# Six down blocks of a routed feed-forward layer in half-precision parts, with the stage borders moved

**Profiler page.** One profiled execution on the slowest core, in us unless ns is written; L12 is line 12 of the kernel. 1 busy time (PEld: TensorE's weight loads), 2 busy tenths in 40 slices (PEclk: granted clock), 3 DMA queues, 4 the chain that ended last, 5 costly groups with the idle time before them and its releaser, 6 DMA issues.

```text
span 293.7 us, 7124 instructions
## 1 busy us (share of the span) xinstructions
PE 273.8 (93%) x2299; PEld 212.9 (72%) x2299; DVE 232.3 (79%) x886; ACT 207.5 (71%) x492; POOL 146.5 (50%) x271
## 2 busy tenths in 40 slices
PE   8687999999999999999999999999999999999680
PEld 7464668778878777777877787787788787867370
DVE  0777878979797979889797979789797879798341
ACT  2444584868787796968687786968687777968552
POOL 2022372837374563827283654738273755646432
PEclk9997999999999999999999999999999999999797
DMA  4611111030212112040302121030302110001001
GB/s 104 195 62 37 36 39 36 3 108 2 76 36 71 38 31 80 0 110 0 102 9 75 36 60 52 2 109 1 109 1 74 37 38 1 28 12 36 2 19 53
DMA packets 20676, 14.09 MB, mean 48 GB/s; under 512 B 1440, under 2 KB 18336, under 8 KB 20640
## 3 DMA queue, kind: packets, MB, share of 16 engines
q1 hardware_dynamic: 20208, 13.25, 15.8%
q10 hardware_dynamic: 432, 0.39, 0.4%
HBM read 9.45 MB, written 4.19 MB: 46 GB/s over the span
## 4 chain that ended last, share of the span: by engine, by line
PE 77%; ACT 5%; DVE 4%; issue 3%; POOL 2%; ACTq 0%; POOLq 0%; DVEq 0%
PE bank_h L1107 19%; PE bank_y L1124 13%; PE bank_o L1063 11%; PE bank_y L1118 10%; PE bank_s L1050 9%; PE bank_a L1026 4%; PE bank_b L1090 3%; PE bank_b L1040 2%; PE bank_a L1040 2%; PE bank_o L1070 2%; PE bank_b L1081 1%; ACT r_parts L489 1%; PE bank_s L1052 1%; ACT z_out L472 1%; DVE g_sb L715 1%
## 5 line engine op out<-in xcount | busy, mean ns | idle before, releaser
L1107 PE MATMUL bank_h<-x1T,up_parts 128*128 128x512 f16 x276 | 73.5, 385 | 1.0 <-DVE g_sb L715 0.9
L295 POOL TENSOR_TENSOR r_parts<-r,r_parts 128x512 f16<-128x512 f32 x48 | 55.0, 1159 | 13.5 <-ACT r_parts L489 13.5
L715 DVE SCALAR_TENSOR_TENSOR g_sb<-bank_h,rootT 128x512 f32<-128x512 f32 x60 | 41.2, 689 | 11.0 <-PE bank_h L1107 10.6
L1124 PEld LDWEIGHTS bank_y<-down_unit,r 128*128 128x128 f32 x384 | 45.3, 192 | 4.3 <-issue 4.0
L1124 PE MATMUL bank_y<-down_unit,r 128*128 128x128 f32 x384 | 48.4, 277 | 0.0
L1050 PE MATMUL bank_s<-xT,wT 128*128 128x512 f32 (+3 forms) x120 | 43.8, 448 | 0.0
L1063 PEld LDWEIGHTS bank_o<-vn,probsT 128*128 128x128 f32 x320 | 38.0, 192 | 6.2 <-issue 5.5
L487 ACT ACTIVATE r<-g_sb 128x512 f32<-128x512 f32 x48 | 29.9, 624 | 17.0 <-PE bank_y L1124 11.5
L1118 PE MATMUL bank_y<-down_parts,r_parts 128*128 128x128 f16 x576 | 39.7, 219 | 0.0
L1107 PEld LDWEIGHTS bank_h<-x1T,up_parts 128*128 128x128 f16 x276 | 25.9, 99 | 18.0 <-issue 1.7
L1118 PEld LDWEIGHTS bank_y<-down_parts,r_parts 128*128 128x128 f16 x576 | 34.2, 98 | 6.1 <-POOL r_parts L295 0.8
(11 more groups left out here) (127 smaller groups left out, 482.3 us busy)
## 6 DMA issues: line engine op xcount, KB each, us to landing
x_sb<-X SPq DMA_DIRECT2D x16, 256.0 KB, 2.8
out<-z_out SPq DMA_DIRECT2D x16, 256.0 KB, 2.4
xT<-XT SPq DMA_DIRECT2D x15, 256.0 KB, 3.0
up_sb<-up SPq DMA_DIRECT2D x1, 384.0 KB, 3.5
down_sb<-down SPq DMA_DIRECT2D x1, 384.0 KB, 4.2
xT<-XT ACTq DMA_DIRECT2D x1, 256.0 KB, 3.4
wk_sb<-Wk ACTq DMA_DIRECT2D x1, 64.0 KB, 1.9
wq_sb<-Wq SPq DMA_DIRECT2D x1, 64.0 KB, 2.2
```

The lines of the kernel that those rows point to most:

```text
L295: pool.tensor_tensor(r2_parts[i % NSLOT][:, LO], r2[b % 3][:], r2_parts[i % NSLOT][:, HI], ALU.subtract)\
L715: dve.scalar_tensor_tensor(out=g_sb[b % 2][:], in0=up_bank(q, b)[:], scalar=0.0, in1=rootT[:], op0=ALU.max, op1=ALU.mult).then_inc(g_set, 1)
L1107: last = pe.matmul(up_bank(q, b)[:], up_parts[:, w, b], x1T[q.par][:, x], start=(n == 0), stop=(n == 2))
L1124: last = pe.matmul(bank_y[:, t * E:(t + 1) * E], r2[b % 3][:, t * P:(t + 1) * P], down_unit[:, WHOLE.index(b)], start=(b == 0 and t == 0), ...
```

**Timings so far.**

| What | Value |
|---|---|
| Time, median of 3 | 297.0 us (296.22 to 297.01) |
| The profiled execution's own time, its span | 295.47 us, 293.7 us |
| TensorE busy | 273.8 us (93%) |
| VectorE busy | 232.3 us (79%) |
| ScalarE busy | 207.5 us (71%) |
| GpSimd busy | 146.5 us (50%) |
| Mean granted TensorE clock | 0.981 |
| Chain of waits that ended last | TensorE 77%, ScalarE 5%, VectorE 4%, GpSimd 2% |
| One step: from one expert sum `z_sb` (L795) to the next, 149.74 to 166.07 us | 16.33 us |

**Reference program.**

```python
x = _layernorm(x + attention(x))                      # softmax over axis=-2
topk_idx, topk_w = _route(x2d, gate_weight, gate_bias)
cw = jnp.zeros((T, E), x.dtype).at[jnp.arange(T)[:, None], topk_idx].add(topk_w)
h = jnp.einsum('th,eih->tei', x, up_weights)
r = jnp.maximum(h, 0.0)
r2 = r * r
routed = jnp.einsum('tei,ehi,te->th', r2, down_weights, cw)
sh = jnp.maximum(x @ shared_up_weight.T, 0.0)
shared = sh * sh @ shared_down_weight.T
x = _layernorm(x + routed + shared)
```

**Patch.** All six down blocks are split into half-precision parts, so the second square, the subtraction on GpSimd and the twelve half-precision products are now done for blocks 3 to 5 too. Three slots hold the parts, so block b waits for the down product of block b - 3. In each engine's order the border of the step moves: up blocks 4 and 5 and down blocks 1 and 2 of a sequence go to the next step on TensorE, with their gating on VectorE, and the routing weight and its root go to the end of the step before on GpSimd. The last sequence's normalised output is made in two halves, one on ScalarE and one on VectorE, and stored in two. `neg_mean` follows `rstd` on GpSimd. The orders written out for the first and last sequences move likewise and are left out here.

```diff
-SPLIT = (0, 1, 2)
+SPLIT = (0, 1, 2, 3, 4, 5)
...
+            def store_half(q, h):
+                after(sp, (z_half_set, z_set)[h], 1, 0 if h == 0 else q.k, 1)
+                sp.dma_start(tokens(out, q.k)[:, 2 * h:2 * h + 2], z_out[q.par][:, 2 * h:2 * h + 2]).then_inc(stored[q.par], 16)
+
+            for k in range(SEQ + 2):
                 if k >= 3:
                     store(s[k - 3])
                 if k + 2 < SEQ:
                     load(s[k + 2])
-            for par in range(2):
-                sp.wait_ge(stored[par], 16 * (SEQ // 2 + 1))
+            store_half(s[SEQ - 1], 1)
+            store_half(s[SEQ - 1], 0)
+            sp.wait_ge(stored[0], 16 * (SEQ // 2 + 1))
+            sp.wait_ge(stored[1], 16 * (SEQ // 2 + 2))
 
...
                 pool.tensor_tensor(var_eps[1][:], mean_var[1][:, :, 1], eps_ln[:], ALU.add).then_inc(z_scale, 1)
-                pool.tensor_scalar(neg_mean[:], mean_var[1][:, :, 0], -1.0, 0.0, ALU.mult, ALU.add).then_inc(z_scale, 1)
                 after(pool, z_scale, 4, q.k, 1)
                 pool.tensor_tensor(rstd[1][:], var_eps[1][:], minus_half[:], ALU.pow).then_inc(z_scale, 1)
+                pool.tensor_scalar(neg_mean[:], mean_var[1][:, :, 0], -1.0, 0.0, ALU.mult, ALU.add).then_inc(z_scale, 1)
                 after(pool, z_scale, 4, q.k, 3)
                 pool.tensor_tensor(z_shift[:], neg_mean[:], rstd[1][:], ALU.mult).then_inc(z_scale, 1)
...
             def step(A, B, C, D):
-                routing_weight(C)
-                root_of_weight(C)
-                low_part(C, 0)
                 low_part(C, 1)
                 z_rstd(D)
                 low_part(C, 2)
                 scale_values(A)
                 rank_differences(B)
+                low_part(C, 3)
+                low_part(C, 4)
                 y_rstd(A)
+                routing_weight(B)
+                low_part(C, 5)
+                root_of_weight(B)
+                low_part(B, 0)
...
+            def normalise_first_half(q):
+
+                after(act, z_scale, 4, q.k, 4)
+                after(act, stored[q.par], 16, q.half, 16)
+                for t in range(2):
+                    last = act.activation(z_out[q.par][:, t, :], z_sb[:, t, :], ACT.Identity, bias=z_shift[:, t:t + 1],
+                                          scale=rstd[1][:, t:t + 1])
+                last.then_inc(z_half_set, 1)
...
             def step(A, B, C, D):
-                gate_exponential(C)
-                square(D, 3)
                 keep_projection(A)
                 square(D, 4)
                 shared_relu(C, 0)
                 square(D, 5)
                 square(C, 0)
+                guess_root(C)
                 shared_relu(C, 1)
-                guess_root(C)
                 square(C, 1)
                 spread_root(C)
                 exponentials(A, 0)
+                exponentials(A, 1)
+                keep_rootT(C)
                 keep_x1T_high(B)
-                keep_rootT(C)
-                exponentials(A, 1)
                 square(C, 2)
                 exponentials(A, 2)
                 exponentials(A, 3)
+                gate_exponential(B)
+                square(C, 3)
                 normalise_z(D)
...
             normalise_z(s[SEQ - 2])
-            normalise_z(s[SEQ - 1])
+            normalise_first_half(s[SEQ - 1])
...
+            def normalise_second_half(q):
+
+                after(dve, z_scale, 4, q.k, 2)
+                after(dve, z_set, 1, q.k, 0)
+                after(dve, stored[q.par], 16, q.half, 16)
+                for t in range(2, NT):
+                    last = dve.tensor_scalar(z_out[q.par][:, t, :], z_sb[:, t, :], mean_var[1][:, t, 0:1], rstd[1][:, t:t + 1],
+                                             ALU.subtract, ALU.mult)
+                last.then_inc(z_set, 1)
+
             def step(A, B, C, D):
+                gated(D, 4)
+                gated(D, 5)
+                attended(B)
                 route_link(C, 8)
                 y_sums(B)
                 y_statistics(B)
@@ -807,23 +850,22 @@
                 route_end(C)
                 keep_values(A, 0)
                 key_max(A, 0)
+                key_max(A, 1)
                 normalise_y(B)
                 key_shift(A, 0)
+                keep_values(A, 1)
                 add_experts(D)
-                key_max(A, 1)
-                keep_values(A, 1)
+                key_shift(A, 1)
                 z_sums(D)
-                key_shift(A, 1)
                 z_statistics(D)
                 gated(C, 2)
                 key_max(A, 2)
+                key_max(A, 3)
+                key_shift(A, 2)
+                keep_x1T_low(B)
+                key_shift(A, 3)
                 gated(C, 3)
-                key_shift(A, 2)
-                key_max(A, 3)
-                key_shift(A, 3)
-                keep_x1T_low(B)
                 invert_sums(A)
-                gated(C, 4)
                 route_link(B, 0)
                 route_link(B, 1)
                 route_link(B, 2)
@@ -831,35 +873,33 @@
                 route_link(B, 4)
                 route_link(B, 5)
                 route_link(B, 6)
-                gated(C, 5)
-                attended(A)
-
+
...
             def step(A, B, C, D):
                 project(A)
+                gate_logits(C)
+                down_block(D, 1)
+                up_block(D, 4)
+                up_block(D, 5)
                 attend(B)
+                values(A, 0)
+                down_block(D, 2)
                 up_block(C, 0)
+                scores(A, 0)
+                down_block(D, 3)
+                scores(A, 1)
                 up_block(C, 1)
-                values(A, 0)
-                down_block(D, 3)
-                scores(A, 0)
                 down_block(D, 4)
+                values(A, 1)
                 down_block(D, 5)
-                scores(A, 1)
-                values(A, 1)
+                up_block(C, 2)
+                up_block(C, 3)
+                turn_root(C)
                 turn_x1(B)
-                up_block(C, 2)
-                turn_root(C)
-                up_block(C, 3)
                 scores(A, 2)
+                scores(A, 3)
                 down_block(C, 0)
-                scores(A, 3)
-                up_block(C, 4)
-                down_block(C, 1)
-                up_block(C, 5)
-                gate_logits(B)
-                down_block(C, 2)
-
+
...
```

More of the change, by code:

```diff
@@ L173, in layer_program @@
         z_sum, z_bn = sem("z_sum"), sem("z_bn")
-        z_stats, z_scale, z_set = sem("z_stats"), sem("z_scale"), sem("z_set")
+        z_half_set, z_stats, z_scale, z_set = sem("z_half_set"), sem("z_stats"), sem("z_scale"), sem("z_set")
         GATE_PARTS, PARTS = 9, 11
@@ L252, in store @@
                 sp.dma_start(tokens(out, q.k), z_out[q.par][:]).then_inc(stored[q.par], 16)
-            for k in range(SEQ + 3):
+            def store_half(q, h):
+                after(sp, (z_half_set, z_set)[h], 1, 0 if h == 0 else q.k, 1)
+                sp.dma_start(tokens(out, q.k)[:, 2 * h:2 * h + 2], z_out[q.par][:, 2 * h:2 * h + 2]).then_inc(stored[q.par], 16)
+            for k in range(SEQ + 2):
                 if k >= 3:
@@ L366, in _ @@
             scale_values(s[2])
+            low_part(s[0], 3)
             rank_differences(s[1])
+            low_part(s[0], 4)
             y_rstd(s[2])
             routing_weight(s[1])
+            low_part(s[0], 5)
             root_of_weight(s[1])
@@ L376, in _ @@
             rank_differences(s[2])
+            low_part(s[1], 3)
+            low_part(s[1], 4)
             y_rstd(s[3])
+            routing_weight(s[2])
+            low_part(s[1], 5)
+            root_of_weight(s[2])
+            low_part(s[2], 0)
             for k in range(4, SEQ):
                 step(s[k], s[k - 1], s[k - 2], s[k - 3])
-            routing_weight(s[SEQ - 2])
-            root_of_weight(s[SEQ - 2])
-            low_part(s[SEQ - 2], 0)
             low_part(s[SEQ - 2], 1)
+            low_part(s[SEQ - 2], 2)
             z_rstd(s[SEQ - 3])
-            low_part(s[SEQ - 2], 2)
+            low_part(s[SEQ - 2], 3)
             rank_differences(s[SEQ - 1])
+            low_part(s[SEQ - 2], 4)
             routing_weight(s[SEQ - 1])
+            low_part(s[SEQ - 2], 5)
             root_of_weight(s[SEQ - 1])
@@ L392, in _ @@
             low_part(s[SEQ - 1], 1)
+            z_rstd(s[SEQ - 2])
             low_part(s[SEQ - 1], 2)
-            z_rstd(s[SEQ - 2])
+            low_part(s[SEQ - 1], 3)
+            low_part(s[SEQ - 1], 4)
+            low_part(s[SEQ - 1], 5)
             z_rstd(s[SEQ - 1])
@@ L517, in _ @@
             exponentials(s[0], 1)
+            keep_projection(s[1])
             exponentials(s[0], 2)
             exponentials(s[0], 3)
-            keep_projection(s[1])
             high_parts()
@@ L529, in _ @@
             shared_relu(s[0], 0)
+            square(s[0], 0)
             shared_relu(s[0], 1)
-            square(s[0], 0)
```

(213 more changed lines are left out.)

2 lines of the change are left out of this document (removed).

**Estimate beforehand.** TensorE, busy for all 40.00 us from 140 to 180 us, was taken to bound the kernel. 297.0 - 11.0 + 2.4 = 288.4 us, with the two end terms cancelling; forecast 288 us, range 284 to 293.5.

**Outcome.** New time over old: 1.0176, so slower.

The changed kernel took 304.49 us in the median of six runs (300.96 to 306.83), the kernel before beside it 296.61 us (295.57 to 297.55). Three of the changed kernel's runs, the profiled one among them (306.83 us, span 305.0 us), are about 4.6 us longer at a lower mean granted clock (0.968 to 0.969, against 0.973 to 0.984; 0.74 from 20 to 40 us in the profile), so the comparison takes the other three (300.96, 302.09 and 302.24 us), the trace is read from 60 us on, and the table of the experiments gives no start for executions of that kind. By that comparison the ratio is 1.0176, 95% interval 1.0130 to 1.0221: about 5.5 us slower, where about 8.6 us faster was forecast.

The account below looks back on a forecast made before the run.

Parts of the forecast that it names:

- What a half-precision down block saves: On TensorE, 0.67 us against 0.90 per down block: 48 x 0.23 = 11.0 us off over 16 sequences.
- the allowance of 0.15 us per step for added latency: Each converted block reaches TensorE about 1.8 us later, mostly hidden; 0.15 us a step shows, 2.4 us in all.
- VectorE's work "near 13.7" us: In each step VectorE stays near 13.7 us, while ScalarE goes to 14.0 and GpSimd to 11.8; all still fit.
- The rivals: From two follow-ups: gate products or ScalarE's added squares set the step; or less GpSimd work helped. No chances given.
- That the end would come out even: At the run's end, about 1 us more for the last block cancels about 1 us saved by halving the last normalisation.
- The case that the prediction made against itself: One late subtraction reaches TensorE each step: about 1.0 us shows, 0.7 saved, step 0.3 us longer, about 301 us; slower 0.10.

**Why the prediction was wrong.**

**What a half-precision down block saves was right.** It was put at 0.67 us against 0.90, for three blocks in 16 sequences. In the changed kernel a block holds TensorE for 0.66 us. And with the rank comparison moved in VectorE's order, so that nothing but TensorE held the step, the step was 15.90 us: the 16.33 of before, less 0.69, plus 0.16 that the moved borders cost by themselves, makes 15.80. The last 0.10 us stay open.

**The step that failed is the allowance of 0.15 us per step for added latency, with VectorE's work "near 13.7" us.** The forecast added the new squares and subtractions to the engines that run them and found that all still fit: a step of 15.6 us, 15.8 with the allowance. But VectorE, to which nothing was added in the steps, went from 14.0 to 15.1 us per step over eleven whole steps (the 13.7 was taken from a stretch of 40 us, which is no whole number of steps), and the step went from 16.33 to 16.43 us. VectorE's rank comparison, two inputs in SBUF, took 1194 ns instead of 415, because GpSimd was subtracting for block 4 at that moment and the comparison ended only after it. The Trainium skill says in "SBUF — State Buffer", section "Who interferes with whom", that a VectorE instruction with two SBUF inputs contends with a GpSimd instruction that reads SBUF, and that whichever issues first keeps the other out until it ends. The trace agrees: the comparison ended 0.29 us after GpSimd's subtraction, and the gating, with one input in PSUM, stayed at 686 ns against 689.

**That wait is the main cause of the measured outcome.** It sits on a loop that closes once per step: gate products, attention, the sum, the comparison, statistics, routing weight and root on GpSimd, the first gating, the low part of x1, and the gate products again, 16.42 us a round. So TensorE's work got shorter and the step did not: 16.43 us instead of 15.8. With block 4's subtraction cut to a quarter of its columns the comparison took 460 ns, the step 15.89 us, and the kernel 293.94 us. With the whole computation, and the comparison moved behind the next statistics, it took 393 ns, the step was 15.90 us, and the kernel took 295.98 us, level with before (0.9982, 0.9948 to 1.0017) where the change had made it 1.8% slower. The rivals fell with it: GpSimd did as much work as in the changed kernel, and ScalarE's added squares were all there.

That the kernel without the wait is only level, and not 8.6 us faster, lies for the most part at its two ends. Between the fourth attention sum `y_sb` (VectorE adds the attention's output to its input, once per sequence) and the last, twelve steps, the kernel before took 195.55 us, the changed kernel 197.35, and 190.92 with the comparison moved: the wait costs 6.4 us there. The 4.6 us that are won without it go at the end and in the start.

**Two other ways through the loop were weaker.** Block 5's subtraction stands between the routing weight and its root on GpSimd; cutting it to a quarter of its columns shortened the step by 0.24 us and left the comparison long. The moved orders alone, with full-precision blocks 3 to 5, had the short comparison and a step of 16.50 us, on which TensorE alone stood: the borders brought no gain of their own, and cost 0.16 us.

**That the end would come out even was wrong, too.** The forecast set about 1 us of added latency of the last block against about 1 us saved by normalising the last output on two engines. The second half held: from the last expert sum to the end of the span it was 7.2 us instead of 8.2. But the last sequences drain with less other work beside them, and there the subtractions are not hidden. In the last one GpSimd subtracts four times in a row, and TensorE takes each down block as it comes:

```profile
292.36 4.50 POOL L301 TENSOR_TENSOR r_parts<-r,r_parts 128x512 f16<-128x512 f32 x4
...
296.91 0.67 PEld L1159 LDWEIGHTS bank_y<-down_parts,r_parts 128*128 128x128 f16 x12 [0.44 <-POOL r_parts L301]
```

From the last attention sum to the end it took 39.44 us; with the same orders and no added squares and subtractions 35.71, before 35.58. The conversion costs 3.7 us there, not 1 (2.6 to 4.3 by the other runs that have all of it). With block 4's or block 5's subtraction cut to a quarter it was 37.5 us.

**The start was not in the sum at all.** The fourth attention sum comes at 63.4 us instead of 62.6, with the conversion or without it, so the moved orders do that. With the orders of the first two sequences put back it came at 62.62 us: they are the whole 0.8 us.

**The case that the prediction made against itself had nearly the right time by luck, and half of the mechanism.** It put the kernel at about 301 us by a late subtraction for which TensorE waits in each step: 1.0 us shows and 0.7 is saved, so a step is 0.3 us longer, which over 16 steps is 301.8 us. The three runs compared took 301.0 to 302.2 us, but the step was only 0.10 us longer; the larger part came from the end and the start. The step was indeed held by a subtraction; but it held VectorE, by running beside it, and TensorE waited at the other end of the loop, ahead of the next gate products.

**What to carry to other kernels.**

Work given to an engine with time to spare is not free where it holds up a busy one, as GpSimd's subtraction here held up VectorE: before adding GpSimd work, look for the VectorE operations with two SBUF inputs that will run beside it, and keep those of them that stand on the chain away from it, or take one input from PSUM, as the gating here did, which ran beside a subtraction at its usual length. An operation that grows without a change of its size is a wait in disguise; compare the mean times of operations of the same shape before and after, on the engines that were not touched as well. And where the limiting engine gets lighter, look for the loop that closes once per step, since its length is the new bound, and price the fill and the drain by themselves, since the latency that the steps hid cost 3.7 us in the drain here. To time a start, take a mark that the change did not move within the step.

**What the runs showed of the hardware that was not expected.**

The addition of the gate's bias, 128x32 with both inputs in SBUF, took 540 to 543 ns instead of 191 in every kernel with the moved orders, with the added subtractions or without: the scaling of the values on GpSimd (1040 ns) ran beside it there. GpSimd's own subtraction kept its 1161 ns (1159 before). With the comparison moved, the order was the other way round: the comparison started at 147.63 us and kept its 0.39 us, and GpSimd's small addition behind the statistics, started at 147.79, took 0.29 us where it took 0.20 in the changed kernel.
